# A two-layer graph and expert network: gather rounds of 7 groups, early dense pieces, and two norms moved

### What is the reference?

```python
xn = _layernorm(x)
h = xn
for l in 1, 2, 3:                      # three mean layers over 50,000 edges, 3,125 nodes, 256 wide
    agg = segment_sum(h[src], dst)
    mean = agg / max(deg, 1)
    h = mean @ Wl + bl + h @ Wr        # relu after the first two
x = x + h + linear_attention(xn)
x = x + routed_ffn(_layernorm(x))      # the half of the rows with the largest router weight
xn = _layernorm(x)
e = leaky_relu(a_src[src] + a_dst[dst])          # graph attention, 4 heads
alpha = softmax of e over the edges of each dst
x = x + relu(segment_sum(alpha * hw[src], dst) + bias) + mixer(xn)
x = x + experts(_layernorm(x))         # this is the third norm; top 2 of 4 experts, and a shared MLP
```

### What was edited?

Mean-layer gathers are counted in rounds of 7 groups, not 14; the one index buffer is refilled in two parts, each behind a landing; TensorE's waits for filler landings at a layer's end go. SyncE asks for the next layer's first dense matrix ahead of the relays of the present layer. The first norm's VectorE work stands between the two count builds, and the destination one-hots of a group are made by one instruction into two buffers. The third norm, its transposes and gate logits are done inside the attention loop, one to three blocks behind, and the loop's first three blocks are unrolled.

```diff
-            rounds = sp.value_load(turns[0:1, 4:5], min_val=2, max_val=NB * TURNS)
+            rounds = sp.value_load(turns[0:1, 3:4], min_val=1, max_val=NB * TURNS)
             for L in LAYERS:
-                for o in range(L * ND, L * ND + ND):
-                    if o:
+                for o in range(L * ND + 1, L * ND + ND + 1):
+                    if o < 3 * ND:
                         for k in range(PIECES):
                             sp.wait_ge(s_adj_used, (o - 1) * PIECES + k + 1)
...
-                        for g in range(AHEAD):
-                            j = k * (2 * AHEAD) + (half * AHEAD + g)
-                            pool.wait_ge(s_free[L], j + 1)
+                    for g in range(AHEAD):
+                        j = k * AHEAD + g
+                        pool.wait_ge(s_free[L], j + 1)
+                        pool.sem_inc(s_taken, 1)
+                        if g == 2:
+                            pool.wait_ge(s_landed[L], k * AHEAD + 1)
+                            indices(4, AHEAD, j + 2)
+                        if g == AHEAD - 1:
+                            pool.wait_ge(s_landed[L], k * AHEAD + 4)
+                            indices(0, 4, j + 1)
+                        if g in (0, 4):
+                            pool.wait_ge(s_idx, first + (k * 2 + (1 + g // 4)))
...
+                    dve.tensor_tensor(ohD[:, ds(n % 2 * U, U), :], iotab[:, b:b + 1, :].broadcast_to((128, U, P)),
+                                      dstf[:, ds(q % NG * U, U)].rearrange("p (u n) -> p u n", n=1).broadcast_to((128, U, P)), ALU.is_equal).then_inc(s_src_onehot, 1)
                     for u in range(U):
...
-                        dve.tensor_scalar(ohD[:, u, :], iota[:, :], boff[:, b:b + 1], dstf[:, t], ALU.add, ALU.is_equal).then_inc(s_src_onehot, 1)
...
+            def normalise(b):
+                row = lambda k: mv[0:P, ds(b, 1), k:k + 1].rearrange("p a k -> p (a k)")
+                dve.wait_ge(s_ln3_dev, b * 2 + 2)
+                dve.reciprocal(row(2), row(2)).then_inc(s_ln3, 1)
+                dve.wait_ge(s_ln3, b * 4 + 7)
+                dve.wait_ge(s_ln3_T, b + 1)
+                dve.tensor_scalar(xls[:, :], blk(x1_all, b), row(0), row(2), ALU.subtract, ALU.mult).then_inc(s_ln3, 1)
+            def late(b):
+                finish(b)
+                dve.wait_ge(s_ln3, b * 4 + 1)
+                dve.nop(nofuse=True)
+                dve.bn_aggr(lst[:, 0, 6:8], lst[:, 0, 0:6]).then_inc(s_ln3, 1)
...
+                    normalise(b - 1)
-            stream(dve, begin, edges, lambda b: None, finish)
+            stream(dve, begin, edges, lambda b: None, late)
...
-                for k in range(AHEAD):
-                    pe.wait_ge(s_landed[L], pe.value_load(turns[0:1, 6 + k:7 + k], min_val=1, max_val=NB * NG))
-                    pe.sem_inc(s_free[L], 1)
...
+            def late(b):
+                if not (isinstance(b, int) and b < 1):
+                    turned(b - 1)
+                if not (isinstance(b, int) and b < 2):
+                    gates(b - 2)
+            spread(0, 0)
+            stream(pe, begin, edges, end, late)
```

More of the change, by code:

```diff
@@ L75, in build @@
         idx = sb("idx", [128, NG * U + SLOTS], I32)
-        idxc = sb("idxc", [128, 2, SLOTS], I32)
-        turns = sb("turns", [1, 14], I32)
+        idxc = sb("idxc", [128, SLOTS], I32)
+        turns = sb("turns", [1, 5], I32)
         degd = sb("degd", [P, ND, 9])
@@ L229, in build @@
         ohS = [flat[:, 1564 * k:1564 * k + SW // 2].bitcast(BF16) for k in (1, 2)]
-        ohD = flat[:, 4692:4692 + U * P // 2].bitcast(BF16).rearrange("p (u n) -> p u n", u=U)
-        srcf = flat[:, 4992:4992 + NG * U]
+        ohD = flat[:, 4692:4692 + U * P].bitcast(BF16).rearrange("p (u n) -> p u n", u=2 * U)
+        srcf = flat[:, 5192:5192 + NG * U]
         counts = [bigk[0:P, k * N:k * N + N] for k in range(ND)]
@@ L414, in body @@
                 end(b)
-            body(0, True, False)
-            with eng.Fori(1, NB - 1) as b:
+            for b in range(3):
+                body(b, b == 0, False)
+            with eng.Fori(3, NB - 1) as b:
                 body(b, False, False)
@@ L581, in _, with indices @@
                     pool.wait_ge(s_stored, L * NB * 16)
-                def indices(half, j):
-                    pool.tensor_copy(idxc[:, half, :], idx[:, ds((base + j) % NG * U, SLOTS)]).then_inc(s_idx, 1)
-                indices(0, 0)
+                def indices(lo, hi, j):
+                    pool.tensor_copy(idxc[:, lo * U:hi * U], idx[:, ds((base + j) % NG * U, (hi - lo) * U)]).then_inc(s_idx, 1)
+                first = rounds * (2 * L) + L
+                indices(0, 4, 0)
                 with pool.Fori(0, rounds) as k:
-                    for half in range(2):
-                        pool.wait_ge(s_idx, rounds * (2 * L) + (k * 2 + (L + half + 1)))
-                        for g in range(AHEAD):
-                            j = k * (2 * AHEAD) + (half * AHEAD + g)
-                            pool.wait_ge(s_free[L], j + 1)
-                            pool.sem_inc(s_taken, 1)
[L593 to L599, removed]
@@ new lines, in _ @@
+                    for g in range(AHEAD):
[10 more added lines that the diff above has]
+                            pool.wait_ge(s_idx, first + (k * 2 + (1 + g // 4)))
+                            pool.sem_inc(s_taken, 1)
+                        for u in range(U):
+                            t = g * U + u
+                            pool.indirect_dma_start(out=G[:, t, 0:D], out_offset=None, in_=tab[L][:, :],
+                                                    in_offset=bass.IndirectOffsetOnAxis(ap=idxc[:, t:t + 1], axis=0)).then_inc(s_slots[L // 2][g], 16)
@@ L600, in _ @@
                 pool.wait_ge(s_idx, rounds * (2 * L + 2) + (L + 1))
-                pool.wait_ge(s_landed[L], rounds * (2 * AHEAD))
+                pool.wait_ge(s_landed[L], rounds * AHEAD)
                 pool.sem_inc(s_gathers_done, 1)
@@ L699, in _ @@
             dve.tensor_copy(qrun[:, 0, 1:NB + 1], qg).then_inc(s_runs, 1)
-            tf = bigk[0:1, 5930:5944]
+            tf = bigk[0:1, 5930:5935]
             tr = bigk[0:1, 5944:5948]
@@ L705, in _ @@
             dve.tensor_copy(tf[:, 2:3], fl[:, 0:1]).then_inc(s_runs_step, 1)
-            dve.tensor_tensor(tf[:, 13:14], qs[:, NB - 1:NB], qg[:, ND - 1:ND], ALU.subtract).then_inc(s_runs_step, 1)
+            dve.tensor_tensor(tf[:, 4:5], qs[:, NB - 1:NB], qg[:, ND - 1:ND], ALU.subtract).then_inc(s_runs_step, 1)
             dve.wait_ge(s_runs_step, 16)
-            dve.tensor_scalar(tr[:, 0:1], tf[:, 13:14], 2 * AHEAD - 0.5, 1.0 / (2 * AHEAD), ALU.add, ALU.mult).then_inc(s_runs_step, 1)
+            dve.tensor_scalar(tr[:, 0:1], tf[:, 4:5], AHEAD - 0.5, 1.0 / AHEAD, ALU.add, ALU.mult).then_inc(s_runs_step, 1)
             dve.wait_ge(s_runs_step, 17)
@@ L718, in _ @@
             dve.wait_ge(s_runs_step, 21)
[L719 to L725, removed]
             dve.tensor_copy(turns[:, :], tf).then_inc(s_runs, 1)
@@ L728, in _ @@
             dve.tensor_copy(since, qg[:, ND - 1:ND]).then_inc(s_runs_step, 1)
-            dve.wait_ge(s_runs_step, 26)
+            dve.wait_ge(s_runs_step, 22)
             dve.tensor_scalar(qg, qg, since, 0.0, ALU.subtract, ALU.max).then_inc(s_runs_step, 1)
             dve.tensor_scalar(qs, qs, since, 0.0, ALU.subtract, ALU.max).then_inc(s_runs_step, 1)
-            dve.wait_ge(s_runs_step, 28)
+            dve.wait_ge(s_runs_step, 24)
             dve.tensor_copy(qrel[:, 0, 1:NB + 1], qg).then_inc(s_runs, 1)
@@ L735, in _ @@
             dve.tensor_scalar(siota, bigv[:, 0:SW].bitcast(I32), -HALF, None, ALU.add).then_inc(s_iota, 1)
[L738 to L752, removed]
+            for b in range(ND):
+                dve.tensor_scalar(iotab[:, b, :], iota[:, :], boff[:, b:b + 1], None, ALU.add).then_inc(s_iota, 1)
@@ L753, in _ @@
+            dve.wait_ge(s_iota, 15)
             dve.wait_ge(s_row_kept, 16)
             for b in range(ND):
+                if b == 1:
+                    for g in range(5):
+                        dve.wait_ge(s_x[g], 16)
+                        for r in range(5 * g, 5 * g + 5):
+                            dve.bn_stats(st6[0:P, r, :], xin[0:P, r, :]).then_inc(s_stats, 1)
+                        for r in range(5 * g, 5 * g + 5):
+                            dve.wait_ge(s_stats, r + 1)
+                            dve.bn_aggr(mv[0:P, r, 0:2], st6[0:P, r, :]).then_inc(s_moments, 1)
+                    for g in range(5):
+                        dve.wait_ge(s_dev, g + 1)
+                        dve.reciprocal(mv[0:P, 5 * g:5 * g + 5, 2], mv[0:P, 5 * g:5 * g + 5, 2]).then_inc(s_stats, 1)
+                        dve.wait_ge(s_stats, NB + g + 1)
+                        for r in range(5 * g, 5 * g + 5):
+                            dve.tensor_scalar(h[0:P, r, :], xin[0:P, r, :], mv[0:P, r, 0:1], mv[0:P, r, 2:3], ALU.subtract, ALU.mult).then_inc(s_normed, 1)
```

(72 more changed lines are left out.)

### Where does the old version spend its time?

One profiled execution on the slowest core, in us unless ns is written; L12 is line 12 of the kernel. 1 busy time (PEld: TensorE's weight loads), 2 busy tenths in 40 slices (PEclk: granted clock), 3 DMA queues, 4 the chain that ended last, 5 costly groups with the idle time before them and its releaser, 6 DMA issues.

```text
span 3114.6 us, 44810 instructions
## 1 busy us (share of the span) xinstructions
PE 2340.2 (75%) x8755; PEld 1573.2 (51%) x8756; DVE 1559.6 (50%) x4212; ACT 373.8 (12%) x914; POOL 1469.8 (47%) x1514
## 2 busy tenths in 40 slices
PE   3987889947788827877775998887666666666797
PEld 2555566725566615655553664444444444445344
DVE  7883445522344304554459416622566666662455
ACT  0000011210011101111111222320000000002122
POOL 0003777776777776775443003313777756520000
PEclk9998999979899969988887998877777777765888
DMA  3003333334333344332222010002444433310000
GB/s 122 3 0 110 106 110 113 114 111 131 108 114 114 117 132 131 109 104 83 73 62 68 6 29 18 18 6 62 125 124 127 118 99 97 88 43 0 10 15 16
DMA packets 135345, 244.48 MB, mean 78 GB/s; under 512 B 42578, under 2 KB 86498, under 8 KB 135060
## 3 DMA queue, kind: packets, MB, share of 16 engines
q0 software_dynamic: 67200, 185.20, 21.3%
q1 hardware_dynamic: 51278, 41.44, 4.3%
q10 hardware_dynamic: 16832, 17.46, 1.8%
HBM read 224.64 MB, written 19.36 MB: 78 GB/s over the span
## 4 chain that ended last, share of the span: by engine, by line
PE 19%; issue 14%; DVE 12%; POOL 9%; DVEq 4%; DMA 2%; ACT 2%; SPq 2%; POOLq 0%; ACTq 0%
POOL G L619 6%; PE PS L1527 4%; PE PS L1777 3%; PE PS L1831 2%; POOL G L598 2%; DVE bigv L959 1%; DVE oh L1112 1%; DVE bigv L961 1%; PE PS L1844 1%; POOL bigv L607 1%; PE PS L1765 1%; DMA wB<-adj 1%; PE PS L1751 1%; SPq L494 1%; PE PS L1744 1%
## 5 line engine op out<-in xcount | busy, mean ns | idle before, releaser
L598 POOL DMA_INDIRECT G<-tab,idxc x1008 | 964.5, 957 | 429.1 <-issue 283.8
L1527 PE MATMUL PS<-G,oh 128*125 x2232 | 593.2, 416 | 162.7 <-SPq L472 86.6
L1527 PEld LDWEIGHTS PS<-G,oh 128*125 128x125 f32 x2232 | 429.0, 201 | 296.3 <-issue 235.5
L619 POOL DMA_INDIRECT G<-gtab,idx x392 | 421.5, 1075 | 283.0 <-issue 117.6
L851 DVE TENSOR_SCALAR oh<-iota,boff,dstf 128x125 f32<-128x125 f32 x1116 | 328.9, 359 | 429.5 <-PE PS L1527 362.7
L1777 PE MATMUL PS<-bigq,oh 128*125 x976 | 369.6, 543 | 118.8 <-DVE oh L1112 118.8
L1777 PEld LDWEIGHTS PS<-bigq,oh 128*125 128x125 f32 x976 | 247.1, 266 | 182.2 <-issue 130.1
L1463 PE MATMUL PS<-G 128*125 128x512 bf16 (+1 forms) x812 | 172.5, 363 | 49.2 <-DVE G L762 48.2
L607 POOL TENSOR_TENSOR bigv<-bigv 125x512 f32<-125x512 f32 x25 | 36.8, 1472 | 306.1 <-DVE bigv L1016 306.1
L1105 DVE TENSOR_TENSOR bigq<-G,bigq x122 | 149.9, 1229 | 34.5 <-issue 34.2
L1463 PEld LDWEIGHTS PS<-G 128*125 128x125 bf16 x812 | 103.1, 138 | 118.8 <-DVE G L762 66.5
(11 more groups left out here) (374 smaller groups left out, 2956.5 us busy)
## 6 DMA issues: line engine op xcount, KB each, us to landing
G<-tab,idxc POOLq DMA_INDIRECT x1008, 2.7
bigq<-drow SPq DMA_DIRECT2D x98, 125.0 KB
wB<-adj SPq DMA_DIRECT2D x25, 305.2 KB
G<-gtab,idx POOLq DMA_INDIRECT x392, 3.0
tab<-bigx ACTq DMA_DIRECT2D x50, 125.0 KB
xs<-in_x_dram ACTq DMA_DIRECT2D x25, 125.0 KB
gtab<-bigv SPq DMA_DIRECT2D x25, 125.0 KB
st<-gtab ACTq DMA_DIRECT2D x25, 125.0 KB
```

Of the source, the lines that this page charges most:

```text
L598: pool.indirect_dma_start(out=G[:, t, 0:D], out_offset=None, in_=tab[L][:, :], in_offset=bass.IndirectOffsetOnAxis(ap=idxc[:, half, t:t + ...
L619: pool.indirect_dma_start(out=G[:, t % SLOTS, :], out_offset=None, in_=gtab[:, :], in_offset=bass.IndirectOffsetOnAxis(ap=idx[:, t:t + 1], ...
L1527: m = pe.matmul(sums_of(L, b), oh[:, u, :], G[:, ring(q, u), 0:D + 1].rearrange("p a d -> p (a d)"), start=first and u == 0, stop=False, s ...
```

### How long did it take before?

| what | value |
|---|---|
| median of 3 runs | 3109.1 us (3107.07 to 3112.94) |
| the profiled execution, its own time | 3116.31 us |
| its span | 3114.6 us |
| granted TensorE clock, mean | 0.846 |
| TensorE matmul busy | 2340.2 us, 75% |
| VectorE busy | 1559.6 us, 50% |
| GpSimd busy | 1469.8 us, 47% |
| ScalarE busy | 373.8 us, 12% |

### What happened to the run time?

Run time went down by 4.7%.

The changed kernel took 2966.65 us, the median of 4 runs (2959.68 to 2970.97), against 3111.02 us before (4 runs). The ratio is 0.9533, with a 95% interval of 0.9509 to 0.9557: 144 us, or 4.7%, off. The profiled execution took 2970.97 us, its span is 2969.0 us, the mean granted TensorE clock 0.864.

What follows compares the result with a forecast made beforehand. Three stages were said to bind differently, the mean layers by GpSimd. From 3109 us, 103 for the mean layers, 7 for the count builds and 21 net for the third norm came off: 2978 us, between 2948 and 3012.

Steps and rivals of the forecast that it cites:

- GpSimd binds the mean layers: Mean layers: GpSimd sets the time at about 5.0 us a group; rounds of 7 take 35 us of it from each layer.
- the GELU waits for the surplus gathers (fillers): End of layer 2: fillers blocked by TensorE until 1637.9 hold back the FFN's GELU; about 30 us without them.
- The asking for dense pieces ahead of time: Layers 0 to 2: early requests give about 20 us at the join to layer 2, offset by GpSimd waiting behind in-order SyncE.
- The stall was said to be costly: Layer 0: GpSimd, waiting for a relay after two groups, stands still until near 304; 17 us lost.
- The count builds: Count builds: they become TensorE-bound, about 0.25 us less for each of 29 groups, 7 us.
- The norm's place gives nothing: First norm's VectorE work, moved between the two count builds: no gain expected.
- The third norm in the attention loop: Attention loop: own stage of 64 us goes, less 5 for a tail; VectorE adds 1.5 us a block, 38 us; net 21.

### Why was the prediction right, and where its steps were off?

The main cause is GpSimd's spare work. In the mean layers the gathers are issued in rounds, and a layer's count is rounded up to whole rounds: with rounds of 14 groups it was 84 for some 71 that are used, with rounds of 7 it is 77. Each group of four indirect gathers costs GpSimd about 5.0 us (four calls at 1.25 us from one to the next, 956 ns of them busy), so seven groups are 35 us. With the rounds of 7 alone put into the old kernel, with the index buffer and the waits that belong to them, the time fell from 3111.1 to 3001.2 us, 110 of the 144 us. The starts of layer 1, of layer 2 and of the FFN's GELU moved forward by 35.7, 69.3 and 102.9 us, about 35 us more at each of the three. By the Trainium skill (DMA: Bandwidth & Descriptors, section SWDGE vs HWDGE vs iDMA) GpSimd computes the descriptors of the DMAs that it issues in software, before a DMA engine moves a byte. By that rule fewer calls leave GpSimd less to do, and the trace agrees: 84 calls fewer (1,008 to 924) took 81 us of GpSimd's busy time with them (964.5 to 883.1), at the same 956 ns a call.

The 35 us come about in two ways. In layers 0 and 1 GpSimd sets the pace: once it had filled its ring in the old kernel (one wait of 30.9 us), it waited less than 15 us in all for TensorE in these two layers, and the next layer's gathers begin only when the last group has landed. In layer 2 it is the other way round: GpSimd waited 99 us for TensorE to free buffers, and fewer groups did not shorten the layer (492 us from its first dense matmul to TensorE's last, before and with the rounds of 7 alone). There the seven groups that went are the ones that could be issued only when TensorE had finished, since the gather ring holds seven groups: 28 calls, from 1637.9 to 1672.8 us, for which the GELU waited 36.96 us. With 77 groups none is left over. TensorE's waits for the surplus groups, which freed those buffers, could only go together with the seven groups, so no run has one without the other. TensorE's clock is not the cause in layers 0 and 1: from the end of the count builds to the first dense matmul of layer 2 it was busy for 684 us before and 688 us after.

Point by point:

- **That GpSimd binds the mean layers was right for layers 0 and 1 and wrong for layer 2; that the GELU waits for the surplus gathers (fillers) was right.** 103 us were forecast for the three layers; the first GELU came 106.7 us sooner, of which 2.7 us came from the count builds ahead of them: 104.0 us. That they agree within 1 us is luck in part. Layer 0 gained 22.5 us where 18 were forecast (GpSimd's first gather of layer 1 at 679.9 instead of 705.0, less the 2.7), and from there to the last dense piece of layer 2 it was 51 where 55 were forecast; the end of layer 2 gave 30.4 us where 30 were forecast.
- **The asking for dense pieces ahead of time costs a stall of GpSimd behind SyncE: right, but most of the stall in layer 0 has another source.** The old kernel let TensorE sit idle for 57.4 us over dense pieces, and a reader of the waits could take that for the gain. With the request put back to its old, late place the changed kernel took 2957.8 us, no longer than the full change (2966.7, intervals of the ratios overlapping). The early request removed 11.3 and 20.9 us of waits on TensorE. It put 15.8 us more of a stall on GpSimd in layer 0 (43.84 against 28.00 us), and GpSimd started layer 1 13.4 us later. In the old kernel the early request alone gave 20.7 us. The prediction had booked 20 us of gain and 17 us of loss to it, nearly nothing in sum, and nothing was measured that is clear of the spread. The other 28.0 us in layer 0 are not the early request's: they stand as 28.0 us in the changed kernel with the late request and as 27.8 us with the rounds of 7 alone, because the index buffer's refill now waits for a landing that SyncE passes on only behind its request for the layer's own second dense matrix. In layer 1 the stall is 10.5 us with the early request and 10.3 us with the late one.
- **The stall was said to be costly: right in kind.** With seven landings relayed ahead of the request for the next layer's matrix (still behind the request for the layer's own second one) the kernel took 2946.6 us, 20 us less. The stall fell to 28.05 us in layer 0 and to 0.20 us in layer 1. So the full change is not the fastest of these kernels. What relaying ahead of every request would give was not run.
- **The count builds were mis-sized: 7 us forecast, 2.7 found.** The first build did get 5.5 us shorter (53.8 to 178.2 before, 36.3 to 155.2 after, from its first matmul to its last sum). The norm, moved between the builds, let it start 17.5 us sooner, and the second then took 20.3 us longer (64.3 to 84.6 us, from the first build's last sum to its own): TensorE stands idle for 27.3 us ahead of it (5.2 before), most of it while VectorE normalizes. "The norm's place gives nothing" left out this loss of 2.8 us. No run has the one-hots or the norm's place alone, so how the 2.7 us divide between them is read from the trace only.
- **The third norm in the attention loop was mis-sized, and this is the largest miss.** The term was an estimated 1.5 us more of VectorE work a block, 38 us in all, against 59 us gained behind the loop, net 21. With the norm put back behind the loop the kernel took 3000.4 us, so the move is worth 34 us. The part behind the loop gives 57.7 us, as forecast. The loop is 18.4 us longer than in the old kernel (548.9 to 567.3 us between the first and the last block's sum), or 0.77 us a block over 24 blocks, and 20.9 us longer than in the changed kernel with the norm behind it (546.4 us), or 0.87 us a block. Late blocks take 18.3 to 18.6 us where blocks of their size took 17.3 to 17.6, about what is added there on VectorE, 1.1 us from 2605.95 to 2607.05; so the 1.5 us were too much. TensorE's own additions, some 2.1 us of transposes and gate logits a block (0.68 + 0.84 + 0.58), do not appear in the period: TensorE still waits for VectorE at each of its three places in the loop, 42.1 us ahead of the spread, 91.6 ahead of the edge matmuls and 75.8 ahead of the new transposes, where before it was 99.1 and 118.8 us at the first two.
- **In sum** 2978 us were forecast and 2966.7 measured. The 20 us too much that the loop was charged, less the 4 us too much expected of the count builds, explain the distance of 11 us to within 5 us.

The parts add up: 110 us for the rounds and 34 us for the third norm make 144 us, the whole. The early dense pieces and the count builds with the moved norm are together worth nothing that these runs can tell from zero.

### What carries over to other kernels?

Where a producer works in fixed rounds, count the items that it makes against those that are used: the surplus is paid at every join if the next stage waits for the producer's end, and it hides under the names of other waits. Here 57.4 us of TensorE's idle time were put down to a load, and asking for that load early took only 20.7 us off. A transfer asked for early from a queue that also relays signals can hold up the one engine that sets the pace; look at what stands behind the request in that queue, and put the relays that the pacing engine needs ahead of it. Work moved into a loop cost here what it added to the engine that paces the loop, about 1.1 us in a late block for 1.1 us on VectorE, and not the sum over the engines.

### What did the runs show that was not expected?

Between executions of kernels that are alike in that stage, the mixer's stage up to the first gather of the attention loop differed by about 10 us. With the dense pieces late it took 99 us at a granted TensorE clock of 0.84, in the full change 110 us at 0.75, by the table of busy times over each stretch (length, then busy time and instructions of TensorE, its weight loads, VectorE, ScalarE and GpSimd, then the clock).

```profile
1930.00:2040.00 110.00, 97.09 (x254) 53.99 (x254) 18.47 (x56) 22.22 (x34) 5.04 (x4) 0.75 0.03 2
```

```profile
1925.00:2024.00 99.00, 85.50 (x253) 47.33 (x251) 18.21 (x55) 22.32 (x34) 5.06 (x4) 0.84 0.04 3
```

The same matmuls are busy for 97.1 us in one and 85.5 us in the other; the 0.75 and the 0.84 are means over stretches at TensorE's two clock levels, 1.2 and 2.4 GHz. What chose between them in a given execution was not tried. Layer 2 does the same: in the five kernels with 77 groups, whose code is alike there, it took 461 to 475 us from its last dense matmul to the first GELU. Each of the two stages could account for most of the spread of 9 to 17 us within the runs of one kernel; only one execution of each has a trace, so this is not shown. Differences below that between two of these kernels, as the 9 us between the medians of the full change and of the one with the dense pieces late, are not read as gains.
